# Attention: maxima tiles shared out to pairs by a weight and placed ahead of scores; spread and sums behind at a pair's end

**Trace summary.** One profiled execution on the slowest core, in us unless ns is written; L12 is line 12 of the kernel. 1 busy time (PEld: TensorE's weight loads), 2 busy tenths in 40 slices (PEclk: granted clock), 3 DMA queues, 4 the chain that ended last, 5 costly groups with the idle time before them and its releaser, 6 DMA issues. The chain is left out here.

```text
span 3430.7 us, 52769 instructions
## 1 busy us (share of the span) xinstructions
PE 3206.6 (93%) x18220; PEld 1946.1 (57%) x18220; DVE 2217.7 (65%) x5309; ACT 1516.8 (44%) x3153; POOL 2041.1 (59%) x1525
## 2 busy tenths in 40 slices
PE   7999998999999999999999999999999995699997
PEld 6888887444545455454555555545555541178886
DVE  5343433867777677676776767767777650368888
ACT  2222221355555555555556555555555553011111
POOL 0000002376676776777677777677676775069999
PEclk9999998899999999999999999999999997799999
DMA  4454545413223233232332323314323202354542
GB/s 181 174 190 177 190 177 177 96 45 92 73 78 91 64 82 79 67 94 67 88 73 57 94 70 85 90 48 98 76 67 91 55 30 71 134 176 162 178 166 89
DMA packets 245080, 359.53 MB, mean 105 GB/s; under 512 B 45236, under 2 KB 82100, under 8 KB 244328
## 3 DMA queue, kind: packets, MB, share of 16 engines
q1 hardware_dynamic: 244840, 356.48, 34.8%
HBM read 219.00 MB, written 134.75 MB: 103 GB/s over the span
## 5 line engine op out<-in xcount | busy, mean ns | idle before, releaser
L823 ACT ACTIVATE probs<-ps_scores 128x512 f32<-128x512 f32 (+3 forms) x2560 | 1217.8, 542 | 979.6 <-PE ps_scores L874 967.7
L681 POOL TENSOR_TENSOR probs<-probs 128x1024 f32<-128x1024 f32 (+2 forms) x640 | 1228.7, 1940 | 508.6 <-PE ps_top L925 508.6
L732 DVE TENSOR_REDUCE maxima<-ps_side 128x1 f32<-128x512 f32 x1536 | 997.2, 682 | 357.1 <-PE ps_side L891 356.8
L891 PE MATMUL ps_side<-k_stack,q_stack 96*128 96x512 f32 (+3 forms) x2560 | 1025.1, 408 | 79.5 <-DVE later_v L757 26.0
L874 PE MATMUL ps_scores<-q_stack,k_stack 98*128 98x512 f32 (+3 forms) x2560 | 972.8, 390 | 7.7 <-ACT probs L823 6.4
L891 PEld LDWEIGHTS ps_side<-k_stack,q_stack 96*128 96x128 f32 x2560 | 490.4, 192 | 369.1 <-DVE maxima L732 150.1
L874 PEld LDWEIGHTS ps_scores<-q_stack,k_stack 98*128 98x128 f32 x2560 | 484.4, 190 | 350.0 <-issue 217.0
L729 DVE CUSTOM_DVE_ANT_0 ps_side<-ps_side,mask_qk 128x128 f32<-128x128 f32 (+3 forms) x1024 | 493.8, 495 | 143.0 <-PE ps_side L891 142.0
L925 PE MATMUL ps_top<-probs,v_in 128*32 128x512 f32 (+3 forms) x5120 | 541.2, 541 | 0.0
L936 PE MATMUL ps_bottom<-probs,ones 128*32 128x512 f32 (+1 forms) x2560 | 308.2, 554 | 3.3 <-POOL probs L681 3.3
L151 POOL TENSOR_TENSOR var_eps<-moments,eps 128x4 f32<-128x4 f32 x16 | 3.2, 200 | 498.3 <-DVE moments L178 498.3
(11 more groups left out here) (159 smaller groups left out, 3601.2 us busy)
## 6 DMA issues: line engine op xcount, KB each, us to landing
qk_scr<-qk_out SPq DMA_DIRECT2D x128, 512.0 KB, 2.8
q_stack<-qk_scr SPq DMA_DIRECT2D x192, 256.0 KB, 5.2
k_stack<-qk_scr SPq DMA_DIRECT2D x192, 256.0 KB, 4.6
x_in<-in_L_attn_x SPq DMA_DIRECT2D x32, 1024.0 KB, 9.7
att_scr<-att_out SPq DMA_DIRECT2D x64, 512.0 KB, 2.7
attT<-att_scr SPq DMA_DIRECT2D x32, 1024.0 KB, 8.0
v_scr<-v_out SPq DMA_DIRECT2D x64, 256.0 KB, 2.0
v_in<-v_scr SPq DMA_DIRECT2D x16, 1024.0 KB, 5.8
```

The lines of the kernel that those rows point to most:

```text
L681: pool.tensor_tensor(probs[:, one, hs, w0:CH], probs[:, one, hs, w0:CH], probs[:, other, hs, w0:CH], ALU.add).then_inc(pair_summed, 1)
L732: nc.vector.tensor_reduce(to, scores, AX.X, ALU.max).then_inc(side_read, 1)
L823: nc.scalar.activation(probs[:, probs_buffer(p, half), h, w0:CH], ps_scores[:, n % BANKS, w0:CH], ACT.Exp, scale=SCALE).then_inc(probs_rea ...
L891: nc.tensor.matmul(ps_side[:, u.bank, 0:width], q_stack[0:QK_ROWS, c, h, tb * P:(tb + 1) * P], k_stack[0:QK_ROWS, par, h, sc * CH:sc * CH ...
```

**Old kernel.**

| | us |
|---|---|
| median of the runs (3427.0 to 3432.71) | 3427.56 |
| the profiled execution, its own time | 3432.47 |
| its span | 3430.7 |
| PE busy | 3206.6 (93%) |
| DVE busy | 2217.7 (65%) |
| POOL busy | 2041.1 (59%) |
| ACT busy | 1516.8 (44%) |
| from 1000 to 2500 us: PE busy | 478.69, 478.69 and 479.57 of each 500 |

**Task.**

```python
B, T, D, HEADS = 4, 2048, 512, 16
q, k, v = [(x @ W).reshape(B, T, 16, 32) for W in (Wq, Wk, Wv)]
scores = jnp.einsum('bthd,bshd->bhts', q, k)
scores = scores * jnp.tril(jnp.ones((T, T)))
attn = jax.nn.softmax(scores / T ** 0.5, axis=-1)
out = jnp.einsum('bhts,bshd->bthd', attn, v).reshape(B, T, D) @ Wo
```

**Change tried.**

`passes` gives each pair a weight from the widths of its own products, and `side_plan` shares the tiles out in proportion to it (20 and 7 for the two pairs of a step with c = 0; 22 for a full pair, 19 for a step's second pair, 20 and 10 for the last two on the diagonal), with a bound by what has been loaded. Before, the tiles were shared out evenly by pairs, at a whole number for each. A tile now stands ahead of its score and not behind it. The spread moves from the first score of a step to the end of the last pair before it, ahead of the top products; the sums behind move from the second score of a step's second pair to the end of that pair; the turn moves from the third score of a pair to the fifth. ScalarE and VectorE follow: `weight` and `invert` move to a pair's end.

```diff
+def passes(starts):
+    return [sum(RT * min(CH, (RT * (c + 1) - j) * P) * (3 - j % 2) for j in (2 * q, 2 * q + 1)) // CH + 2 - 3 * (q == 1)
+            for c in [s % TC for s in range(len(starts) - 1)] for q in range(PAIRS_OF[c])]
...
+    weights = passes(starts)
+    weighed = [sum(weights[:p]) for p in range(pairs + 1)]
...
-    done = [due[0]]
+    done, exact = [due[0]], due[0]
     for p in range(pairs):
-        rate = max([-(-(due[q] - done[-1]) // (q - p)) for q in range(p + 1, pairs + 1) if due[q] > done[-1]], default=0)
-        done.append(min(behind[-1], done[-1] + rate))
+        rate = max([(due[q] - exact) / (weighed[q] - weighed[p]) for q in range(p + 1, pairs + 1)])
+        loaded = max(s for s in range(steps) if s < TC or starts[s - TC + 1] + 2 <= p)
+        exact = min(behind[loaded + 1], exact + max(0, rate) * weights[p])
+        done.append(math.ceil(exact - 1e-6))
...
+    start.append(use("spread", 0))
     plan = []
     for p in range(pairs):
-        spots = [[] for _ in range(2 * HG)]
+        spots = [[] for _ in range(2 * HG + 1)]
         n = done[p + 1] - done[p]
-        first = [s for s in range(steps) if starts[s] == p]
+        first = [s for s in range(steps) if starts[s] == p + 1]
         second = [s for s in range(steps) if starts[s] + 1 == p]
...
         for q in range(2 * HG):
-            if q == 0:
-                spots[q] += [use("spread", s) for s in first]
-            if q == 1:
-                spots[q] += [use("behind", s) for s in second]
-            if q == 2:
+            if q == HG:
                 spots[q] += [use("turn", s) for s in turns]
             spots[q] += [use("tile", *step_of(done[p] + x)) for x in range(n * q // (2 * HG), n * (q + 1) // (2 * HG))]
+        spots[2 * HG] += [use("spread", s) for s in first] + [use("behind", s) for s in second]
...
-                    if q == HG:
+                    if q == 2 * HG:
                         for s in ended(p, 4):
                             invert(s)
...
+            weight(0)
             for p in range(PAIRS):
                 for q in range(2 * HG):
                     exps(p, q // HG, q % HG)
-                    if q == 1:
-                        for s in begun(p, 0):
-                            weight(s)
+                    if q == 2 * HG - 1:
+                        for u in plan[p][2 * HG]:
+                            if u.kind == "spread":
+                                weight(u.step)
...
             for p in range(PAIRS):
                 for q in range(2 * HG):
-                    take_scores(p, q // HG, q % HG)
                     for u in plan[p][q]:
                         use_side(u)
+                    take_scores(p, q // HG, q % HG)
+                for u in plan[p][2 * HG]:
+                    use_side(u)
                 if p >= 1:
                     tops(p - 1, 0)
                     tops(p - 1, 1)
```

More of the change, by code:

```diff
@@ L3 @@
 from concourse.alu_op_type import AluOpType as ALU
+import math
 from contextlib import ExitStack
@@ L899, in spread @@
             def spread(u):
+                if u.step == 0:
+                    pe.wait_ge(const_ready, 2)
                 pe.wait_ge(nm_stored, 64 * (u.step + 1))
@@ L942, in _ @@
                 use_side(u)
-            pe.wait_ge(const_ready, 2)
             for p in range(PAIRS):
                 for q in range(2 * HG):
-                    take_scores(p, q // HG, q % HG)
                     for u in plan[p][q]:
                         use_side(u)
+                    take_scores(p, q // HG, q % HG)
+                for u in plan[p][2 * HG]:
+                    use_side(u)
                 if p >= 1:
```

**Predicted.** TensorE was taken to bound the attention, standing still in open waits and hidden in long matmul records. From 3427.6 us, 64.9 us off and 10 us back gave about 3372 us, between 3330 and 3425.

**Outcome.** The edit hardly moved the run time (+0.16%).

| | us |
|---|---|
| before, median (3426.83 to 3438.51) | 3430.9 |
| after, median (3428.46 to 3442.6) | 3436.43 |
| ratio after to before, 95% interval | 1.0016 [1.0009, 1.0024] |
| span of the profiled execution, before / after | 3430.7 / 3438.6 |
| PE busy, before / after | 3206.6 / 3246.3 |

The kernel became slower by 5.5 us, though a large change was made to the order of its longest stage. (The scores run from 617 to 2877 us of the span, a longer stretch than the one given with the profile before.)

The account below looks back on a forecast made before the run.

Parts of the forecast that it names:

- open waits: At the start of steps, TensorE waits for the spread's bank and VectorE's reading of the sums; nearly all 64.9 us go.
- sharing of tiles: Tiles moved from short to full pairs by the new weights: between 41 us gained and 60 us lost, counted 10 lost.
- a tile ahead of its score: At a pair's first score, a tile ahead starts VectorE 0.24 us earlier, which helps the full pairs.
- the later turn: The turn, placed later in a pair, leaves less slack for storing the negated maxima, which may cost some us.
- The light pairs: Short pairs, from first score to top products: 4.11 us becomes 2.5 us, 1.6 us gained for 64 pairs, 103 us.
- A tile moved into a heavy pair: In full pairs, each of about 258 tiles costs between 0.24 us (62 us in all) and 0.63 us (163 us).
- way to the other side: Moved tiles cost 163 us in full pairs, save 62 in short ones: about 3464 us; chance of slower 0.17.

**Why the prediction was wrong.**

The forecast was 3372 us, from 64.9 us of open waits taken off and 10 us lost by the new sharing of tiles. The kernel took 3436.43 us, 5.5 us more than the 3430.9 us of the kernel before.

**The main cause is an order that was changed on TensorE and not on ScalarE.** The turn of the negated maxima was put ahead of a score, but ScalarE went on copying it behind the exponential of that same score. The bank of the turn, one of three, is so held over a tile, a score and an exponential (a mean of 2.1 us over the turns, 1.2 us before). VectorE did not pass its own waiting instruction: it stood 61.9 us in all ahead of the 60 `nm_lo` (its reading of that bank) between 700 and 2800 us, 43.8 before. In the pair that begins at 1450.40 us a tile that TensorE started at 1452.63 us, for 0.50 us, lay behind it and was read only from 1454.45 us. With the copy alone moved ahead of the exponential the changed kernel took 3388.18 us, 48.3 us less, and TensorE's waits for that bank fell from 34.8 to 2.8 us. All of this was gained in the pairs that hold a turn (33.08 to 30.32 us for the four in each group of 20 pairs); an estimated 10 us of it is TensorE's clock, which fell behind those same waits and no longer did. With the copy left and the tiles and turns put back behind their scores it took 3407.56 us. Either mending takes the time below that of the kernel before. Moving the turn from the fifth score back to the third hardly did (3429.06 us; the bank was still held 1.9 us, and the waits for it stayed at 32.4 us), because the copy then too stood behind the exponential of the score that follows the turn.

**The step that failed** is the sentence that left the new place of tiles and turns out of the sum. It took a tile ahead of its score for a help, because VectorE starts 0.24 us earlier, and saw in the later turn only less slack for storing the negated maxima, "some us". The store was in time: TensorE has no wait for it from 700 to 2700 us. What was missed is that a turn moves ahead of its score together with the tiles, and that its bank is occupied until two other engines have read it, one after the other. The diff showed it: in ScalarE's loop the lines behind the exponential are not touched, while on TensorE the two calls change places. As changed, the new place cost 28.9 us (3436.43 against 3407.56 us with tiles and turns behind their scores); with ScalarE's copy moved along it gained 19.4 us (3388.18). The difference, 48.3 us, is nearly as large as the whole forecast gain.

**The open waits** at the start of steps (64.9 us) did go: none of their rows is left. The first and the last pairs of steps became 6.5 us shorter in each group of 20 pairs, 104 us over 16 groups. That includes this, the fewer tiles of the last pairs and two turns in each group that moved out of first pairs. Two other runs show the term nearly alone: with the weights alone the kernel took 3469.19 us, and with the spread and the sums moved as well, and the turn at the fifth score, but tiles and turns still behind their scores, 3407.56 us. The 61.6 us between them, an estimated 10 us of it the clock, are close to the 64.9 us counted.

**The sharing of tiles** was inside its bounds, but its loss was put too low. The forecast counted 10 us lost, between 41 us gained and 60 us lost; the weights alone, on the kernel before, made it 38 us slower (3469.19 us). Both halves missed the same way. The light pairs (the last of each step) were to give 1.6 us each, 103 us in all; in that run they gave 5.2 us in a group, 1.3 us each, 83 us in all. A tile moved into a heavy pair (any other) was put between 0.24 us (TensorE's pace) and 0.63 us (VectorE's), and the 10 us counted put all of them at 113 us; in that run the other pairs lost 7.8 us in a group for 16 tiles, 0.49 us for each, 125 us in all. In the changed kernel it is the same: the six heavy pairs with no other change (4, 8, 9, 14, 15, 17) took eight tiles more and 3.92 us more in a group, 0.49 us for each. So an extra tile there costs twice TensorE's own pace, toward VectorE's.

**The sum, term by term**: the forecast was 55 us below the kernel before, the kernel with the copy moved ahead was 42.4 us below. That these lie near each other is in part luck: the sharing lost 28 us more than was counted, and tiles ahead of their scores, with no term in the sum, gave 19.4 us back.

**The forecast's way to the other side** (every moved tile at VectorE's full 0.63 us, 3464 us) was not what happened. The time ended near the old one because two amounts of like size cancelled: 104 us gained in light and first pairs; 62 us (eight heavy pairs, 3.86 us in a group) and 47 us (four pairs with a turn, 2.91 us) lost. The price of a moved tile, 0.49 us, did lie nearer to that full pace than to TensorE's.

The Trainium skill (Perfetto Trace Analysis, "Per-engine timelines") says that VectorE and ScalarE work strictly in the order of their queues. The trace agrees: VectorE was idle for 1.27 us ahead of `nm_lo`, and read a tile that was ready by then only behind it. The same page of the Trainium skill ("Identifying the Most-Contended Engine") calls matmul busy time no good measure of how close TensorE is to its limit. The trace agrees: that time rose by 39.7 us for the same work while the kernel became slower.

What stays open: what even sharing is worth once ScalarE's order fits was not tried, so the share of the weights in the 42.4 us is not known. With the faulty order, even sharing was 10 us slower than the weights (3446.35 and 3436.43 us), but by the estimate below its falls of the clock cost 22 us more, so that difference says nothing for the weights.

**What to carry to other kernels.**

When a producer's instruction is moved past another one in its stream, move its reader past the matching one in the reader's stream: an in-order engine that reads "behind the exponential of score q" is right only while the producer makes the item behind score q too. Before pricing such a move, write down for each shared bank who makes, who reads and who releases it, and what stands ahead of each reader in its own queue. And read waits by what holds the bank, not by where the waiter stands in the loop: here moving the turn by two scores was worth 7 us and moving its reader by one instruction 48 us.

**What the runs showed of the hardware beyond this.**

A stall of TensorE of under a microsecond was in some places followed by a fall of its granted clock. The pair of the changed kernel that begins at 888.89 us waited 0.21 and 0.74 us for side banks, as that pair does in nearly every group. But here the windows read (length, busy us of PE, PEld, DVE, ACT, POOL, then the granted clock as a share, DMA share, GB/s):

```profile
892.00:894.00 2.00, 1.25 (x5) 0.48 (x3) 1.28 (x3) 1.34 (x4) 0.91 (x1) 1.00 0.00 0
894.00:895.00 1.00, 0.90 (x3) 0.30 (x2) 1.00 (x4) 0.43 (x1) 0.00 (x0) 0.76 0.04 11
895.00:896.00 1.00, 1.00 (x5) 0.20 (x8) 0.87 (x2) 0.60 (x1) 0.00 (x0) 0.50 0.11 30
896.00:897.00 1.00, 1.00 (x12) 0.30 (x8) 0.00 (x0) 0.00 (x0) 0.00 (x0) 0.50 0.16 54
897.00:898.00 1.00, 1.00 (x12) 0.29 (x8) 0.00 (x0) 0.00 (x0) 0.00 (x0) 0.53 0.29 92
898.00:899.00 1.00, 1.00 (x12) 0.12 (x4) 0.00 (x0) 0.00 (x0) 0.43 (x1) 1.00 0.37 125
```

For about 3.4 us the clock was at 0.50, the lower of its levels (1.2 of 2.4 GHz). The pair took 10.35 us, where its median is 8.75. Such falls came in three groups of the changed kernel, twice in each, and not in its others with the same waits. Summed over windows of 10 us from 700 to 2700 us as (1 - clock) x 10, they cost an estimated 5 us in the kernel before, 10 in the changed one, 32 with even sharing, 26 with even sharing and the turn at the third score, 10 with the weights alone, 5 with the turn back at the third score, and nothing in the two mended kernels (the copy ahead, or tiles and turns behind their scores). With even sharing every one of these falls came in a pair that holds a turn, behind the waits for the turn's bank. That is 27 us more than in the kernel before, and the kernel with even sharing was only 15 us slower, so by this estimate the clock alone accounts for its loss; with the turn at the third score besides, it is 21 us against 14 us. That the stalls set the falls off is not shown: in that last kernel five of the falls came in the last pair of a step, with no gap over 0.1 us between TensorE's matmul records in the 4 us before. The Trainium skill (TensorE: Matmul & The Clock Gate, Part 1) gives the same two levels, and the 0.50 agrees.
